# Row maxima of a head group over slots 1 to 29 instead of 1 to 27, in an eight-core attention kernel

**Profiler page.** The page is one execution under the profiler, slowest core; times in us unless marked ns, Lnnn a source line. Parts: engine busy times, 40 slices in busy tenths (PEclk is TensorE's granted clock), DMA queues, the critical chain, the costliest instruction groups (busy, mean ns, idle before and its releaser), DMA issues.

```text
span 912.4 us, 10788 instructions; the slowest of 8 cores (894.3 to 912.4 us)
## 1 busy us (share of the span) xinstructions
PE 757.4 (83%) x3750; PEld 316.5 (35%) x3750; DVE 558.0 (61%) x942; ACT 465.2 (51%) x977; POOL 157.5 (17%) x172
## 2 busy tenths in 40 slices
PE   3686977785878986999879788878998899899988
PEld 2344543541344321333423122213333433333434
DVE  6688678769754568765554767676677563521201
ACT  1223334131444643776563445556764565788682
POOL 4102332023220023111002211231111002411000
PEclk9988889797798997999999969998999999999999
DMA  8965447600330300636414030645303020430000
GB/s 192 303 167 136 96 146 142 110 1 8 51 59 0 43 5 0 133 50 87 102 62 78 0 58 1 81 60 98 47 1 47 1 36 7 88 47 2 1 0 24
DMA packets 37085, 58.59 MB, mean 64 GB/s; under 512 B 6375, under 2 KB 25191, under 8 KB 35747
## 3 DMA queue, kind: packets, MB, share of 16 engines
q1 hardware_dynamic: 31798, 43.87, 25.5%
q0 software_dynamic: 2064, 10.88, 4.5%
q10 hardware_dynamic: 3168, 3.15, 1.2%
HBM read 46.03 MB, written 11.80 MB: 63 GB/s over the span
## 4 chain that ended last, share of the span: by engine, by line
PE 61%; DVE 22%; ACT 7%; issue 5%; DMA 4%; SPq 0%; POOL 0%; DVEq 0%; ACTq 0%; POOLq 0%
PE ps L744 12%; PE ps L732 10%; DVE maxima L1349 10%; PE ps L710 8%; PE ps L796 6%; PE ps L898 6%; DMA k_stage<-in_x 3%; ACT arena L1082 3%; PE ps L911 3%; PE ps L831 3%; PE ps L866 2%; PE ps L857 2%; PE ps L814 2%; DVE newton L1298 2%; PE ps L966 1%
## 5 line engine op out<-in xcount | busy, mean ns | idle before, releaser
L1349 DVE TENSOR_REDUCE maxima<-ps 128x2 f32<-128x1024 f32 x256 | 311.9, 1223 | 163.1 <-PE ps L710 162.3
L1082 ACT ACTIVATE arena<-ps 128x512 f32<-128x512 f32 x512 | 276.7, 600 | 209.9 <-PE ps L732 208.8
L732 PE MATMUL ps<-q_stage,k_stage 99*128 99x512 bf16 x512 | 167.0, 403 | 25.6 <-ACT arena L1082 15.0
L710 PE MATMUL ps<-k_max,q_max 64*128 64x512 bf16 x512 | 106.0, 413 | 59.5 <-DVE maxima L1349 58.2
L744 PE MATMUL ps<-arena,v_stage 128*32 128x512 f32 x1024 | 141.8, 627 | 0.0
L732 PEld LDWEIGHTS ps<-q_stage,k_stage 99*128 99x128 bf16 x512 | 36.4, 98 | 181.8 <-ACT arena L1082 99.0
L621 POOL TENSOR_TENSOR arena<-arena,tab 128x256 f32<-128x256 f32 x48 | 34.4, 746 | 322.2 <-issue 184.3
L796 PE MATMUL ps<-wqkv,xT 128*128 128x512 f32 x148 | 76.2, 641 | 7.1 <-issue 2.4
L710 PEld LDWEIGHTS ps<-k_max,q_max 64*128 64x128 bf16 x512 | 24.6, 94 | 165.4 <-DVE maxima L1349 126.6
L655 POOL TENSOR_TENSOR e_sb<-e_sb,rsum 128x512 f32<-128x512 f32 x38 | 39.5, 1040 | 185.9 <-DVE rsum L1441 185.9
L898 PE MATMUL ps<-e_sb,w 128*128 128x256 f32 (+3 forms) x240 | 59.9, 392 | 2.0 <-ACT e_sb L1141 2.0
(11 more groups left out here) (135 smaller groups left out, 765.8 us busy)
## 6 DMA issues: line engine op xcount, KB each, us to landing
k_stage<-k_parts SPq DMA_DIRECT2D x96, 128.0 KB, 5.5
k_parts<-k_stage SPq DMA_DIRECT2D x16, 384.0 KB, 4.4
k_max<-k_parts SPq DMA_DIRECT2D x48, 128.0 KB, 6.2
v_in<-v_tiles SPq DMA_DIRECT2D x16, 256.0 KB, 5.9
k_stage<-in_x ACTq DMA_DIRECT2D x6, 512.0 KB, 7.7
wqkv<-in_wqkv POOLq DMA_DIRECT2D x2, 1536.0 KB, 12.8
w<-in_w POOLq DMA_DIRECT2D x2, 1364.0 KB, 10.7
v_tiles<-v_in SPq DMA_DIRECT2D x4, 512.0 KB, 6.3
```

The lines of the kernel that those rows point to most:

```text
L710: ins = mm(ps[:, bank + rg, :], q_max[r, hg % 2, hp, w * P:w * P + P], k_max[r, hp, ch * CQ:ch * CQ + CQ], start=True, stop=True)
L732: mm(ps[:, score_bank(hg, jt, h), :], k_stage[0:KALL, k % RING, h, at:at + P], q_stage[0:KALL, hg % 2, h, :], start=True, stop=True).then_ ...
L1082: nc.scalar.activation(probs[:, e % PROBS, :], ps[:, score_bank(hg, jt, h), :], ACT.Exp).then_inc(a_exp, 1)
L1349: v.tensor_reduce(maxima[:].rearrange("p (r x) c -> p r x c", r=2)[:, :, hp * QW + w, ch:ch + 1], ps[:, bank:bank + 2, :], AX.X, ALU.max). ...
```

**Old kernel.**

| | before |
|---|---|
| median of 3 runs | 918.37 us (911.89 to 922.75) |
| profiled execution | 914.16 us, span of the slowest core 912.4 us |
| spans of the cores | 894.3 to 912.4 us |
| granted TensorE clock, by core | 0.927 to 0.946 |
| TensorE matmul busy | 757.4 us (83%) |
| VectorE busy | 558.0 us (61%) |
| ScalarE busy | 465.2 us (51%) |
| GpSimd busy | 157.5 us (17%) |
| maxima reductions on VectorE | 256 of 1223 ns, 311.9 us |
| exponentials on ScalarE | 512 of 600 ns, 276.7 us in their line |

**Reference program.**

```python
x = L0_attn_x
xn = _layernorm(x, axis=-1)
x = x + _L0_attn_ref(xn, ...) + _L0_ffn_ref(xn, ...)
...
# in _L0_attn_ref
dots = jnp.einsum('bhid,bhjd->bhij', q, k) * scale
attn = jax.nn.softmax(dots, axis=-1)
out = jnp.einsum('bhij,bhjd->bhid', attn, v)
```

**Modification.** In phases 1 to 3 the 64 pairs lie over slots 1 to 29 instead of 1 to 27. The number of pairs in slots 1 to 29 was 2 or 3 (ten slots of three, seventeen of two, none in 28 and 29) and is 2 or 3 (six slots of three, twenty-three of two). In phase 0 its 61 pairs lie over slots 0 to 29 instead of 0 to 28. The negation moves from slot 28 to slot 29. The transpose and the split move from the end of slot 29 to slot 30: behind the first quarter in phases 1 to 3, at the end of the slot in phase 0.

```diff
 def max_of_slots(phase):
     if phase == 0:
-        return spread_over(0, 29, MAXP - EARLY)
+        return spread_over(0, 30, MAXP - EARLY)
     if phase == NHG:
         return [0] * NK
-    return spread_over(1, 28)
+    return spread_over(1, 30)

-NEGATED_AT, TRANSPOSED_AT, SPREAD_AT = 28, 29, 3
+NEGATED_AT, TRANSPOSED_AT, SPREAD_AT = 29, 30, 3
...
 # TensorE, a slot
                     scores(hg, jt, 0)
                     scores(hg, jt, 1)
                     take(local_steps, [0])
+                    if jt == TRANSPOSED_AT and phase < NHG:
+                        max_transposed(phase)
                     maxima_taken(1)
...
                 maxima_taken(MAXP)
-                if jt == TRANSPOSED_AT and phase < NHG:
+                if phase == 0 and jt == TRANSPOSED_AT:
                     max_transposed(phase)
...
 # VectorE, a slot
                     take(local_steps, [0], in_chain)
+                    if jt == TRANSPOSED_AT and phase < NHG:
+                        max_split(phase)
                     reduced(1)
...
                     if jt == NEGATED_AT:
                         max_negated(phase)
-                    if jt == TRANSPOSED_AT:
+                    if jt == TRANSPOSED_AT and phase == 0:
                         max_split(phase)
```

**After the run.** The kernel now needs 1.0% more time.

The change made the kernel slower: 925.39 us in the median of 20 runs against 915.24 us for the kernel before, timed beside it; the ratio is 1.0103 (95% interval 1.0078 to 1.0128). The profiled execution has a span of 923.9 us on its slowest core, core 3, against 912.4 us.

What follows compares the result with a forecast made beforehand. TensorE, busy for 83% of the span, was taken to bound the kernel, with its waits for VectorE as the reachable idle time. The terms -10 + 3 + 2 + 1 = -4 us gave 914 us, range 905 to 924.

Steps and rivals of the forecast that it cites:

- I keep 10 us: Phases 1 to 3: 12 fewer third pairs shorten TensorE's waits for reductions by 16 us, of which 10 us remain.
- The price of 1.33 us: Phases 1 to 3: a third pair in a slot waited 1.33 us; 12 fewer of them give 16 us.
- what comes back in slots 28 and 29: These slots now have four or five pairs and second pairs wait too, so 16 us of gain shrinks to 10.
- may stand for about 1 us in each phase: Phase ends: TensorE reaches the transpose after two scores and may wait about 1 us per phase, 3 us in all.
- I add 2 us: End of phase 2: negation behind slot 29's Newton chain makes the transpose wait, adding 2 us.
- Phase 0, priced at 1 us: Phase 0: the split moves one slot later, which costs 1 us.
- The strongest way to the other side: TensorE stands some 4 us at every phase end's transpose, third pairs' waits only move: about 928 us; slower by over 1%: 0.13.

**Why the prediction was wrong.**

The forecast was 914 us, 4 us less than the 918.37 us that the first 3 runs of the kernel before had given. The kernel took 925.39 us, 10 us more than the one before, which over 20 runs took 915.24.

The main cause is the hand-over of the maxima at the end of a phase (last maxima pair, negation, transpose, split, and the load of the three max rows), which the change pushes against the phase's end. The last maxima pair releases 8 key loads (in phases 0 to 2) and 16 query loads (in phases 1 and 2) for a later head group, and SyncE issues them in program order ahead of the three small max rows that the next phase's first score waits for. In the changed kernel the rows of phase 1 left 7.5 us after they were ready, and TensorE waited 5.9 us on core 5. With the rows issued first and the negation ahead of the Newton chain, and the spread kept, the kernel took 909.63 us, a ratio of 0.9941 to the kernel before, where the changed one has 1.0103. Moving only the 16 query loads out of the way gave 922.69 us: the rows then left at once but landed 6.9 us later, behind the megabyte of keys. With the negation earlier as well it was 921.68 us (1.0087). Only putting the second half of the key loads behind the rows, on top of these two, gave the 909.63 us.

- "I keep 10 us" from the shorter waits. The direction and the mechanism were right, the size was somewhat too large. The waits for the reductions fell by 6.3 us on core 5 (58.0 to 51.7), and slots 0 to 29 of phases 1 to 3 became 7.3 us shorter in the mean of the cores. The price of 1.33 us for each of the 12 slots that no longer have a third pair was read from one slot, and what comes back in slots 28 and 29 was a guess; which of the two was off is not shown.
- TensorE "may stand for about 1 us in each phase", before the transpose. Right in phase 3 (1.1 us on core 3), and in phase 1 it did not wait for the negation there.
- "I add 2 us" for the end of phase 2, where VectorE has the Newton chain (the small steps of a norm's inverse root) ahead of the negation. This is a step that failed. In the kernel before, the split came out behind that chain and the next phase's first score waited 3.8 us, and I took the new wait to replace the old one nearly in full. But a wait for the transpose stands in the middle of slot 30, ahead of values and scores that ScalarE needs, and it lasted 6.1 us. With negation, transpose and split in their new slots and the pairs where they had been, phase 2's last four slots took 23.8 us instead of 18.5, and the kernel 918.96 us (ratio 1.0055).
- The term that is missing altogether, and the step that failed most: what the last pair releases on SyncE's queue. The kernel before has the same order with two slots more of slack, and even so its rows in phase 1 left 1.3 us after the split (core 5), with no wait at the score. I read the waits of TensorE and the chain on VectorE and did not ask what the DMA queue does between the split and the rows. In slots 30 and 31 the three phases lost 7.4, 4.2 and 1.4 us, 13.0 in all, where I had 5 (1 for each transpose and 2 for phase 2).
- The clock. I priced waits at their length. After the wait at the end of phase 2 the clock was at 0.50 for the 10 us that followed on core 3, and eight value matmuls took 1.94 us instead of 1.06. Over the kernel, in the mean of the cores, the half-clock time rose from 114.9 to 139.7 us and TensorE's busy time by 10.0 us, while its idle time rose by only 1.6. The Trainium skill (TensorE: Matmul & The Clock Gate, What's actually happening) has it that a throttled clock is the default and activity releases it, with which the halved clock after the wait agrees. The Trainium skill (TensorE: Matmul & The Clock Gate, HAM oscillation — how this bites in real kernels) puts the cost at half of the throttled time. By that the 24.8 us here would cost an estimated 12 us; the measured 10.0 us is a little under it.
- Phase 0, priced at 1 us for a split that comes one slot later: the first score came 3.7 us later. The missing term is the same: 8 key loads stand ahead of the rows there too, and with the rows first and phase 0 spread as in the changed kernel the first score came at 261.6 us, as before the change, instead of 265.3. What it weighs in the kernel's time stays open, as with phase 0 alone put back the kernel still took 923.96 us.
- The strongest way to the other side that I named, 928 us through 4 us of standing before the transpose at every phase end, was near in its size by luck, as its mechanism was another: TensorE stood before the transpose for long in one phase only, and in phase 1 it was the DMA.

**What to carry to other kernels.**

Before work is moved towards the end of a stage, list everything that its last piece releases, on the DMA queues too, and compare the slack that was there with the time that this list takes. A small transfer that a critical engine waits for is issued ahead of large ones that are needed only much later. The balance of a stage and its hand-over are to be changed together: here the same spread cost 0.5% with one hand-over and gained 0.6% with the other.

**What the runs showed of the hardware.**

Three rows of 4 KB, issued from SyncE, landed in 1.7 us with nothing ahead of them, and in 6.9 us right behind 8 loads of 128 KB from the same queue (core 5, end of phase 1). The Trainium skill (DMA: Bandwidth & Descriptors, Queues, rings and completion order) says that a queue of SyncE is one ring on each of the same 16 DMA engines and that an engine takes its descriptors in ring order; the two landing times agree. Issuing itself takes time: 16 query loads of 16 KB kept SyncE's queue for 8.51 us, about 0.53 us each (0.46 to 0.56 at the other phase ends and in the kernel before).

Steps of the Newton chain of the norms took several times as long while GpSimd worked beside it. In the kernel before (core 4), VectorE and GpSimd at the end of phase 2:

```profile
605.17 0.19 DVE L1298 SCALAR_TENSOR_TENSOR newton<-rn 128x32 f32<-128x32 f32 x1
605.21 2.81 POOL L621 TENSOR_TENSOR arena<-arena,tab 128x256 f32<-128x256 f32 x4 [15.41 <-ACT arena L1068]
605.40 0.61 DVE L1299 TENSOR_TENSOR newton<-newton,ss 128x32 f32<-128x32 f32 x1
...
607.97 2.53 POOL L627 TENSOR_TENSOR arena<-arena,tab 128x512 f32<-128x512 f32 x2
608.10 1.21 DVE L1300 SCALAR_TENSOR_TENSOR rn<-newton,rn 128x32 f32<-128x32 f32 x1
...
610.58 0.19 DVE L1299 TENSOR_TENSOR newton<-newton,ss 128x32 f32<-128x32 f32 x1
```

A step of 128x32 takes 0.19 us alone, 0.61 to 0.66 beside GpSimd's 128x256 products and 1.2 beside its 128x512 ones, and 0.19 again once they are done. One GpSimd instruction took 0.70 us (2.81 for 4) and 1.26 us (2.53 for 2), so a slowed step is about as long as one of them. That this overlap causes it was read from the order in time, not tried by itself. The Trainium skill (GPSIMD Engine Reference, Specifications) says that GpSimd and VectorE share their interfaces to SBUF and contend when a VectorE instruction has two inputs there or runs in a two-port mode. The steps with two inputs agree. The changed kernel's trace also has one with a single input, a TENSOR_SCALAR of 128x32 that took 1.18 us on core 3; in which mode it ran no run here shows.

The clock can differ much between two nearly equal schedules: with the queries loaded earlier, phase 3 had 3.4 us at half clock on every core; with the negation moved ahead as well it had 10.2 to 22.8 us, 20.5 in the mean, though its instructions differ in the place of one reduction only, and took 5.0 us longer. What lowered the clock there no run shows.
